# One audio-tower kernel: the order of its stages changed, and each row-broadcast issued as one transfer

## The chip, the cores and the metric

The kernel runs on one core of one Trainium2 chip. The metric is device microseconds of one execution, lower is better. Engines by their short names: PE (TensorE), DVE (VectorE), ACT (ScalarE), POOL (GpSimd), SP (SyncE, which here only issues transfers). ACT issues transfers too, from its own queue.

## The reference, cut to what matters

x is (32, 256, 64). Everything is float32.

```python
def reference(x, ...):
    # token selection: the best 204 of 256 rows of each batch, gated by their score
    scores = einsum('bnd,d->bn', x, w) + b[0]
    top_scores, top_indices = top_k(scores, 204)
    h = take_along_axis(x, top_indices[..., None], axis=1) * sigmoid(top_scores)[..., None]
    # attention of one head over D = 64, on the layer-normed rows
    n = (h - mean) / sqrt(var + 1e-5)
    q, k, v = n @ Wq.T + bq, n @ Wk.T + bk, n @ Wv.T + bv
    prob = softmax(q @ k.T / 8)          # rows with q[:, 0] == 0 or k[:, 0] == 0 give 0
    h = h + (prob @ v) @ Wo.T + bo
    # experts: all 8 are computed, 2 of them are weighted by the router
    n = (h - mean) / sqrt(var + 1e-5)                  # the tower's layer norm
    n2 = (n - mean) * rsqrt(var + 1e-5) * gamma + beta  # the router's and experts' own
    w_full = softmax of the top 2 of (n2 @ Wr + br), 0 for the others
    y = sum over e of (gelu(n2 @ W1[e] + b1[e]) @ W2[e] + b2[e]) * w_full[..., e]
    return h + y
```

## The kernel before, in words

The 32 batches go in 8 units of 4 (UNITS = 8, UB = 4). A unit is held transposed: 128 partitions are 2 halves (p = 0, 1) of 64 features, and 408 columns (C) are 2 batches of 204 rows each, in 4 groups (G) of 102 rows (Q).

Before the experts there is a loop over stages s = 0 to 7, written out by hand in the same order of stages for each engine. In stage s each engine works on several units at once: scores and selection of unit s+1 (compare, one_hot, select), the first layer norm of unit s (centre, squares, variance, var_eps, inverse_std, turn_std), attention of unit s-1 (normalise writes zT, then project, values, scores(u, 0), scores(u, 1), row_max, softmax, turn_exp), the weighted sum and its denominators for unit s-2 (attend, one_over_den, turn_den, copy_denT, copy_OT), and the second layer norm for unit s-3 (residual, centre2, squares2, variance2, var_eps2, inverse_std2, turn_std2), with normalise2 for unit s-4. Engines run their instructions in the order written and wait on semaphores, so a late operand holds everything queued behind it on that engine.

Several values are one number per row and are needed along 64 partitions. The way there is through DRAM: PE turns them into 8 partitions x 102 (L821, L834, L838), ACT copies them to SBUF (copy_stdT, copy_denT, copy_std2T), SP writes them to DRAM (write_std, write_den, write_std2: 8 rows of 408 bytes), waits for that to land, and reads them back with `spread`, each line of 408 numbers repeated over 64 partitions: rbc (reciprocal deviations, for zT), rdbc (one over the denominators, for attn on POOL), rbc2 (for uT). SP's order in a stage is write_std2, read_std2, write_scores, read_scores, write_std, write_den, read_std, read_den; read_std2, read_scores, read_std and read_den each first wait for their write to land.

After the stages come 64 expert steps k (unit n = k // 8, expert e = k % 8). PE does hidden(k), hidden(k+1), second(k-2), second(k-1); ACT does gelu(k); DVE multiplies by the router's weights (`weighted`, L1280), reading mb; POOL adds up (gather). mb holds the weights of 4 experts, 4 x 408 numbers, repeated over 64 partitions for each half; read_mix fetches them for unit n and one half of the experts from `mixd` in DRAM, 16 such fetches in all. There are 3 buffers mb. The first two fetches (unit 0) are on SP's queue; the others on ACT's, after gelu(8n-1) and gelu(8n+1) (for unit 1 after gelu(5) and gelu(7)). second(k) waits for weighted(k-2). Finished units are stored from SP, 102 partitions each (L343).

Of the kernel before, what the change touches and what calls it, by code (L numbers as in the profile page):

```python
# [6 lines left out]
def audio_tower_kernel(  # L7
# [35 lines left out]
    B, N, D = x.shape  # L43
# [9 lines left out]
    C = 2 * S  # L53
# [15 lines left out]
    with ctx:  # L69
# [199 lines left out]
        def read_mix(queue, n, half):  # L269
            queue.wait_ge(mixd_ok, 16 * (n + 1))  # L270
            if n >= MB:
                queue.wait_ge(ye_ok, NE * (n - MB + 1))
            e0, e1 = half * NE // 2, (half + 1) * NE // 2
            for i, p in enumerate(halves):
                queue.dma_start(mb[n % MB][p, e0:e1, :].rearrange("p e c -> p (e c)"),
                                mixd[n, i * NE + e0:i * NE + e1, :].rearrange("e c -> (e c)").partition_broadcast(D))\
                    .then_inc(mb_in[n % MB][half], 16)

        @block.sync
        def _(sp):  # L280
# [22 lines left out]
            def spread(dst, line, done):  # L303
                for i, p in enumerate(halves):
                    sp.dma_start(dst[p, :], line[i * G:(i + 1) * G, :].rearrange("g q -> (g q)").partition_broadcast(D))\  # L305
                        .then_inc(done, 16)

# [107 lines left out]
        def _(pool):  # L415
# [39 lines left out]
            def scale_out(u):  # L455
                pool.wait_ge(OT_ok, u + 1)
                pool.wait_ge(rd_in, 32 * (u + 1))
                if u >= 1:
                    pool.wait_ge(h1_ok, u)
                pool.tensor_tensor(attn[:, :], OT[:, :], rdbc[:, :], ALU.mult).then_inc(attn_ok, 1)  # L460
# [50 lines left out]
        def _(act):  # L511
# [149 lines left out]
            for s in range(UNITS):  # L661
# [21 lines left out]
                if (u := unit(s, 1)) is not None:  # L683
                    softmax(u, 0, [1])
                if (u := unit(s, 2)) is not None:
                    copy_denT(u)
                if (u := unit(s, 3)) is not None:
                    squares2(u)
                if s == UNITS - 1:
                    gap_tanh(0)  # L690
                if (u := unit(s, 2)) is not None:
                    copy_OT(u)
                if s == 1:
                    prepare_ffn()
                if s >= 1 and (u := unit(s, -2)) is not None:
                    exp_neg(u)
                if (u := unit(s, 1)) is not None:
                    softmax(u, 1)

# [48 lines left out]
        def _(pe):  # L748
# [225 lines left out]
            for s in range(UNITS):  # L974
# [16 lines left out]
                if (u := unit(s, 1)) is not None:  # L991
                    project(u)
                    values(u)
                variance(s)
                if (u := unit(s, 1)) is not None:
# [4 lines left out]
                if (u := unit(s, 2)) is not None:  # L1000
                    attend(u, 0)
                if s >= 1:
                    turn_std(s)
# [3 lines left out]
                if (u := unit(s, 3)) is not None:  # L1007
                    centre2(u)
                if (u := unit(s, 1)) is not None:
                    scores(u, 1)  # L1010
                if (u := unit(s, 3)) is not None:
# [62 lines left out]
        def _(dve):  # L1074
# [71 lines left out]
            def normalise(u):  # L1146
                if u == 0:
                    dve.wait_ge(rb0_ok, 1)
                else:
                    dve.wait_ge(rb_in, 32 * u)  # L1150
                if u >= 2:
                    dve.wait_ge(vp_ok, u - 1)
                    dve.wait_ge(qkp_ok, u - 1)
                dve.tensor_tensor(zT[u % 2][:, :], c_ps, rbc[:, :], ALU.mult).then_inc(z_ok, 1)  # L1154
# [45 lines left out]
            def normalise2(u):  # L1200
                dve.wait_ge(rb2_in, 32 * (u + 1))
                dve.tensor_tensor(uT[:, u, :], c2_ps, rbc2[:, :], ALU.mult).then_inc(u_ok, 1)
# [70 lines left out]
            def weighted(k):  # L1273
                n, e = divmod(k, NE)
                dve.wait_ge(yp_ok, k + 1)
                if e % (NE // 2) == 0:
                    dve.wait_ge(mb_in[n % MB][e // (NE // 2)], 32 * (n // MB + 1))
                if k >= 4:
                    dve.wait_ge(acc_ok, k - 3)
                dve.scalar_tensor_tensor(out=ye[k % 4][:, :], in0=y_ps[k % 2], scalar=b2_col[:, e:e + 1],  # L1280
                                         in1=mb[n % MB][:, e, :], op0=ALU.add, op1=ALU.mult).then_inc(ye_ok, 1)
# [28 lines left out]
            for s in range(1, UNITS):  # L1310
# [3 lines left out]
                if s >= 2 and (u := unit(s, -1)) is not None:  # L1314
                    compare(u, 0)
                if (u := unit(s, 2)) is not None:
                    one_over_den(u)
                normalise(s - 1)
                if (u := unit(s, -1)) is not None:
                    compare(u, 1)  # L1320
                if s == UNITS - 1:
                    route(0, 0)
                if (u := unit(s, 3)) is not None:
                    residual(u)
                copy_v(s - 1)
                var_eps(s)
                if s == UNITS - 1:
                    route(0, 1)
                row_max(s - 1, 0)
                if (u := unit(s, 4)) is not None:  # L1330
                    normalise2(u)
                if s == UNITS - 1:
                    route(0, 2)
                if (u := unit(s, -1)) is not None:
                    one_hot(u)
                if s == UNITS - 2:
                    dve.wait_ge(pick_ok, 2 * UNITS)
                    dve.tensor_copy(fall_s, falling[:, :]).then_inc(dve_prep, 1)
                    dve.wait_ge(dve_prep, 8)
                row_max(s - 1, 1)  # L1340
                if (u := unit(s, 3)) is not None:
# [77 lines left out]
```

## Time and profile before

| | us |
|---|---|
| median of 2 runs (lowest, highest) | 262.54 (262.01, 263.07) |
| the profiled execution | 260.55 |
| its span, first to last instruction | 258.5 |

The page says how busy each engine was over the span; PE 87%, DVE 65%, ACT 54%, POOL 46%, at a granted TensorE clock of 0.994 of full speed. The stages last from the start to about 121 us, where the last unit's zT is written, and the experts' steps from 133 us to 252 us. A number is worth only what its stretch makes of it: the stages are bound by what waits for whom, the experts by PE.

### The profile page before, as it was taken

The page shows a single profiled execution, that of the slowest core. Times are in us where ns is not written, and L with a number is a line of the kernel's source. Part 1 is how long each engine was busy: PE and PEld are TensorE (multiplying, and loading weights), DVE is VectorE, ACT ScalarE, POOL GpSimd, SP SyncE. Part 2 cuts the span into 40 slices and gives each one's busy share as a digit, 9 for nine tenths or more (in the row PEclk, how much of TensorE's full clock was granted, in tenths as well). Part 3 has the DMA queues.
Part 4 walks back from the last instruction along what each step waited for, and adds up shares of the span by engine and source line. Part 5 has one row for each costly group of instructions (what it writes and reads, how often), then busy time and mean ns, then how long its engine had stood idle before and what let it go on. Part 6 is the DMA issues. An engine that isn't in the chain of part 4 may idle for free.

```text
span 258.5 us, 5026 instructions
## 1 busy us (share of the span) xinstructions
PE 225.1 (87%) x1585; PEld 126.2 (49%) x1585; DVE 168.1 (65%) x512; ACT 139.8 (54%) x341; POOL 119.0 (46%) x112
## 2 busy tenths in 40 slices
PE   0569986979797989998989899999999999999991
PEld 0436764646465666676654253445344443444330
DVE  4997687887969787576574457284665638283353
ACT  1311384565656575747585446554566556556640
POOL 2515250434525252333023558558565636665662
PEclk9999999999999999999999999999999999999997
DMA  4246331333322320202444480572739375573911
GB/s 115 31 141 188 84 115 41 101 91 105 78 85 66 115 71 32 69 32 72 115 108 108 135 192 3 137 159 52 175 90 240 75 185 156 127 158 94 205 32 32
DMA packets 19795, 27.20 MB, mean 105 GB/s; under 512 B 5306, under 2 KB 16826, under 8 KB 19770
## 3 DMA queue, kind: packets, MB, share of 16 engines
q10 hardware_dynamic: 6256, 13.50, 21.5%
q1 hardware_dynamic: 13514, 13.38, 18.7%
q8 instruction: 13, 0.21, 0.4%
q14 instruction: 12, 0.10, 0.1%
HBM read 24.89 MB, written 1.98 MB: 104 GB/s over the span
## 4 chain that ended last, share of the span: by engine, by line
PE 58%; DVE 13%; issue 10%; DMA 6%; POOL 4%; ACT 3%; SPq 3%; ACTq 0%; DVEq 0%; POOLq 0%
PE PD L943 18%; PE PD L957 16%; PE PD L869 3%; DVE ahead L1127 3%; DMA rdbc<-rdend 3%; SPq L305 2%; PE PD L893 2%; DVE nmax L1171 2%; PE PD L810 2%; POOL rstd L447 2%; PE PD L903 2%; PE PD L919 2%; PE PD L798 2%; ACT E L596 2%; PE PD L847 2%
## 5 line engine op out<-in xcount | busy, mean ns | idle before, releaser
L635 ACT ACTIVATE hid<-PD,b_eff 128x816 f32<-128x816 f32 x64 | 56.6, 935 | 27.9 <-PE PD L943 24.7
L1280 DVE SCALAR_TENSOR_TENSOR ye<-PD,b_col,mb 128x408 f32<-128x408 f32 x64 | 40.9, 640 | 47.2 <-PE PD L957 46.4
L471 POOL TENSOR_TENSOR acc<-acc,ye 128x408 f32<-128x408 f32 x52 | 54.7, 1051 | 33.0 <-DVE ye L1280 30.4
L943 PE MATMUL PD<-uT,w_g 64*128 64x408 f32 x256 | 53.0, 530 | 0.4 <-ACT hid L635 0.4
L957 PE MATMUL PD<-hid,w_sb 128*64 128x408 f32 x256 | 51.1, 519 | 0.2 <-DVE ye L1280 0.2
L596 ACT ACTIVATE E<-PD,nmax 102x204 f32<-102x204 f32 x64 | 26.5, 422 | 21.1 <-DVE nmax L1171 21.1
L943 PEld LDWEIGHTS PD<-uT,w_g 64*128 64x128 f32 x256 | 21.9, 186 | 19.2 <-ACT hid L635 7.0
L957 PEld LDWEIGHTS PD<-hid,w_sb 128*64 128x64 f32 x256 | 15.5, 136 | 32.0 <-issue 26.7
L447 POOL TENSOR_TENSOR rstd<-veps,neg_half 102x8 f32<-102x8 f32 x8 | 13.1, 1638 | 36.4 <-DVE veps L1144 36.4
L453 POOL TENSOR_TENSOR rstd<-veps,neg_half 102x8 f32<-102x8 f32 x8 | 13.1, 1639 | 30.0 <-DVE veps L1198 30.0
L1127 DVE SCALAR_TENSOR_TENSOR ahead<-srow,score,PD 128x256 bf16<-128x256 f32 x56 | 23.4, 474 | 1.3 <-DMA srow<-scored 1.3
L1171 DVE TENSOR_REDUCE nmax<-PD 102x2 f32<-102x408 f32 x32 | 17.1, 577 | 10.8 <-PE PD L869 10.8
L798 PE MATMUL PD<-pick,X 128*64 128x204 f32 x128 | 15.8, 396 | 1.5 <-DVE pick L1136 1.5
L881 PE MATMUL PD<-ident,E 102*102 102x102 f32 x128 | 14.2, 254 | 3.4 <-ACT ET L606 2.3
L869 PE MATMUL PD<-kT,qT 64*102 64x204 f32 x128 | 15.0, 353 | 0.2 <-ACT kT L586 0.2
L1136 DVE TENSOR_TENSOR pick<-row_no,PD 128x1632 f32<-128x1632 f32 (+1 forms) x10 | 15.1, 1509 | 0.1
L810 PE MATMUL PD<-H,center 128*128 128x408 f32 x16 | 8.2, 597 | 7.9 <-DVE zT L1154 7.0
L881 PEld LDWEIGHTS PD<-ident,E 102*102 102x102 f32 x128 | 11.6, 131 | 6.4 <-ACT E L596 5.1
L893 PE MATMUL PD<-ET,v 102*64 102x204 f32 x128 | 14.4, 348 | 0.0
L606 ACT ACTIVATE ET<-PD 102x816 f32<-102x816 f32 x14 | 11.9, 851 | 3.6 <-PE PD L881 3.6
L441 POOL TENSOR_TENSOR X<-X,gate 128x512 f32<-128x512 f32 x8 | 8.3, 1042 | 11.9 <-DVE gate L1112 6.4
L471 POOL TENSOR_TENSOR acc<-H,ye 128x408 f32<-128x408 f32 x8 | 8.4, 1048 | 10.0 <-DVE ye L1280 10.0
(153 smaller groups left out, 331.8 us busy)
## 6 DMA issues: line engine op xcount, KB each, us to landing
mb<-mixd ACTq DMA_DIRECT2D x28, 408.0 KB, 5.6
srow<-scored SPq DMA_DIRECT2D x7, 512.0 KB, 3.7
rdbc<-rdend SPq DMA_DIRECT2D x16, 102.0 KB, 2.7
rbc<-rstd2d SPq DMA_DIRECT2D x16, 102.0 KB, 2.8
mb<-mixd SPq DMA_DIRECT2D x4, 408.0 KB, 5.4
X<-in_x ACTq DMA_DIRECT2D x6, 256.0 KB, 2.9
rbc<-rstdd SPq DMA_DIRECT2D x14, 102.0 KB, 2.7
out<-y SPq DMA_DIRECT2D x7, 204.0 KB
```

What stands on the lines that cost most here:

```text
L471: pool.tensor_tensor(acc[n % 4][:, :], H[:, n, :] if e == 0 else acc[n % 4][:, :], ye[k % 4][:, :], ALU.add)\
L596: last = act.activation(E[pr][:, p, qt, :], S_ps[pr][:, p, qt * S:(qt + 1) * S], ACT.Exp, bias=nmax[pr][:, p * R + qt:p * R + qt + 1], sca ...
L635: act.activation(hid[k % 4][:, :, :], hid_ps[k % 2][:, :, 0:C], ACT.Gelu, bias=b1_eff[:, e:e + 1]).then_inc(hid_ok, 1)
L798: last = pe.matmul(hT_ps[halves[p], cols(pr, 0, R)], X[:, u * UB + b, t * D:(t + 1) * D], pick[u % 2][:, b * T + t, :], start=(t == 0), st ...
L869: last = pe.matmul(S_ps[pr][:, p, qt * S:(qt + 1) * S], qT[halves[p ^ pr], pr, qt * Q:(qt + 1) * Q], kT[halves[p ^ pr], pr, :], start=True ...
L881: last = pe.transpose(ET_ps[:, p, kt * S + qt * Q:kt * S + (qt + 1) * Q], E[pr][:, p, qt, kt * Q:(kt + 1) * Q], ident[0:Q, 0:Q])
L893: last = pe.matmul(OT_ps[halves[p], cols(pr, 0, R)], v[u % 2][:, pr, kt, p, 0:D], ET[pr][:, p, kt * S:(kt + 1) * S], start=(kt == 0), stop ...
L943: last = pe.matmul(hid_ps[k % 2][:, p, 0:C], w1_g[halves[p], e, :], uT[halves[p], n, :], start=True, stop=True)
L957: last = pe.matmul(y_ps[k % 2][halves[p], :], w2_sb[:, e, :], hid[k % 4][:, p, :], start=True, stop=True)
L1127: dve.scalar_tensor_tensor(out=ahead[:, g, :], in0=line, scalar=score[u % 3][:, g:g + 1], in1=order[:, (1 - t) * P:(1 - t) * P + N], op0=A ...
L1171: dve.tensor_reduce(nmax[pr][:, p * R:(p + 1) * R], S_ps[pr][:, p, :].rearrange("q (r s) -> q r s", r=R), AX.X, ALU.max, negate=True).then ...
L1280: dve.scalar_tensor_tensor(out=ye[k % 4][:, :], in0=y_ps[k % 2], scalar=b2_col[:, e:e + 1], in1=mb[n % MB][:, e, :], op0=ALU.add, op1=ALU. ...
```

## The change

Two things are done. First, the order of some steps inside a stage is changed on three engines:

- ACT: the exponentials of the second half of the scores go ahead of copy_denT and copy_OT, with squares2 between their two parts.
- PE: variance(s) ahead of values(u); scores(u, 1) directly behind attend(u-1, 0), ahead of turn_std, attend(u-1, 1), turn_den and centre2.
- DVE: one_over_den behind normalise and compare(u, 1) (it was ahead of normalise); var_eps ahead of copy_v; row_max(s-1, 1) ahead of one_hot.

Second, `spread` and `read_mix` issue one transfer to all 128 partitions instead of two transfers to 64 each. The source is now a pattern of three dimensions: 2 halves, 64 repeats (step 0), and the run of the line. The semaphore targets go from 32 to 16 per use.

```diff
@@ read_mix
-            for i, p in enumerate(halves):
-                queue.dma_start(mb[n % MB][p, e0:e1, :].rearrange("p e c -> p (e c)"),
-                                mixd[n, i * NE + e0:i * NE + e1, :].rearrange("e c -> (e c)").partition_broadcast(D))\
-                    .then_inc(mb_in[n % MB][half], 16)
+            rows = mixd[n].rearrange("(p e) c -> p e c", p=2)[:, e0:e1, :].rearrange("p e c -> p (e c)")
+            queue.dma_start(mb[n % MB][:, e0:e1, :].rearrange("p e c -> p (e c)"),
+                            rows[:, None, :].to_broadcast([2, D, NE // 2 * C])).then_inc(mb_in[n % MB][half], 16)
@@ spread
-                for i, p in enumerate(halves):
-                    sp.dma_start(dst[p, :], line[i * G:(i + 1) * G, :].rearrange("g q -> (g q)").partition_broadcast(D))\
-                        .then_inc(done, 16)
+                rows = line.rearrange("(p g) q -> p (g q)", p=2)[:, None, :].to_broadcast([2, D, C])
+                sp.dma_start(dst[:, :], rows).then_inc(done, 16)
@@ ACT, in the loop over s
                     softmax(u, 0, [1])
+                    softmax(u, 1, [0])
+                if (u := unit(s, 3)) is not None:
+                    squares2(u)
+                if (u := unit(s, 1)) is not None:
+                    softmax(u, 1, [1])
                 if (u := unit(s, 2)) is not None:
                     copy_denT(u)
-                if (u := unit(s, 3)) is not None:
-                    squares2(u)
+                    copy_OT(u)
                 if s == UNITS - 1:
                     gap_tanh(0)
-                if (u := unit(s, 2)) is not None:
-                    copy_OT(u)
...
-                if (u := unit(s, 1)) is not None:
-                    softmax(u, 1)
@@ PE, in the loop over s
                     project(u)
+                variance(s)
+                if (u := unit(s, 1)) is not None:
                     values(u)
-                variance(s)
...
                     attend(u, 0)
+                if (u := unit(s, 1)) is not None:
+                    scores(u, 1)
                 if s >= 1:
                     turn_std(s)
...
                     centre2(u)
-                if (u := unit(s, 1)) is not None:
-                    scores(u, 1)
@@ DVE, in the loop over s
-                if (u := unit(s, 2)) is not None:
-                    one_over_den(u)
                 normalise(s - 1)
                 if (u := unit(s, -1)) is not None:
                     compare(u, 1)
+                if (u := unit(s, 2)) is not None:
+                    one_over_den(u)
...
                     residual(u)
+                var_eps(s)
                 copy_v(s - 1)
-                var_eps(s)
...
                     normalise2(u)
+                row_max(s - 1, 1)
...
-                row_max(s - 1, 1)
```

The waits on rb_in, rd_in, rb2_in and mb_in follow (16 instead of 32 per use). The code behind the loop over s is not reordered.

## Rows read from the trace of the kernel before

**Rows 1.** The page: busy time (part 1), 40 slices of PE (part 2)
```profile
PE 225.1 (87%) x1585; PEld 126.2 (49%) x1585; DVE 168.1 (65%) x512; ACT 139.8 (54%) x341; POOL 119.0 (46%) x112
...
PE   0569986979797989998989899999999999999991
```

**Rows 2.** The line that writes zT (L1154): how often, ns, first and last start
```profile
L1154 DVE TENSOR_TENSOR zT<-PD,rbc x8: 574/583/584, 27.7 to 121.3; 128x408 f32<-128x408 f32 x8
```

**Rows 3.** Timeline of one stage: start us, us, engine, line, operation [idle before]
```profile
68.41 0.58 DVE L1154 TENSOR_TENSOR zT<-PD,rbc 128x408 f32<-128x408 f32 x1
...
69.14 0.92 PE L810 MATMUL PD<-H,center 128*128 128x408 f32 x2 [1.57 <-DVE zT L1154]
...
73.65 1.07 DVE L1171 TENSOR_REDUCE nmax<-PD 102x2 f32<-102x408 f32 x2 [0.67 <-PE PD L869]
...
75.43 0.26 SPq L310 DMA_DIRECT2D rstdd<-rstdT  x1
...
76.12 0.23 ACT L561 ACTIVATE rdenT<-PD 8x102 f32<-8x102 f32 x1
...
76.74 1.09 SPq L305 DMA_DIRECT2D rbc<-rstdd  x2
...
77.65 1.07 DVE L1171 TENSOR_REDUCE nmax<-PD 102x2 f32<-102x408 f32 x2 [0.68 <-PE PD L869]
77.93 1.18 SPq L305 DMA_DIRECT2D rdbc<-rdend  x2
...
79.87 0.21 ACT L596 ACTIVATION_READ_ACCUMULATOR E<-PD,nmax 102x1 f32 x1
...
82.69 0.58 DVE L1154 TENSOR_TENSOR zT<-PD,rbc 128x408 f32<-128x408 f32 x1
```

**Rows 4.** The page, part 6: transfers by tile, median us from issue to landing
```profile
mb<-mixd ACTq DMA_DIRECT2D x28, 408.0 KB, 5.6
srow<-scored SPq DMA_DIRECT2D x7, 512.0 KB, 3.7
rdbc<-rdend SPq DMA_DIRECT2D x16, 102.0 KB, 2.7
```

**Rows 5.** DMA view, 245.5 to 250 us: one store of 102 partitions; slices, packets, queue
```profile
DMA  0132333333223344433322210000000000000000
...
DMA packets 414, 0.21 MB, mean 46 GB/s; under 512 B 6, under 2 KB 414, under 8 KB 414
...
q1 hardware_dynamic: 414, 0.21, 18.5%
```

**Rows 6.** The same view, 72 to 75.5 us: one srow transfer to 128 partitions
```profile
DMA  0000000000171929698995949446442020000000
...
DMA packets 144, 0.52 MB, mean 150 GB/s; under 512 B 16, under 2 KB 16, under 8 KB 144
...
q1 hardware_dynamic: 144, 0.52, 39.3%
```

**Rows 7.** The same view, 86.3 to 90.5 us: another srow transfer, less crowded
```profile
DMA packets 154, 0.54 MB, mean 127 GB/s; under 512 B 25, under 2 KB 25, under 8 KB 153
...
q1 hardware_dynamic: 153, 0.53, 31.0%
```

**Rows 8.** The same view, 226 to 229 us: two 64-partition mb transfers together
```profile
DMA packets 136, 0.71 MB, mean 235 GB/s; under 512 B 28, under 2 KB 28, under 8 KB 136
...
q10 hardware_dynamic: 136, 0.71, 103.7%
```

**Rows 9.** Timeline of the SP queue after the last stage: the first mb transfers
```profile
125.76 1.23 SPq L275 DMA_DIRECT2D mb<-mixd  x2
```

**Rows 10.** Chain that ended last, expert part: start us, us, what
```profile
181.89 1.52 PE PD L957 x8
...
183.59 1.57 PE PD L943 x8
...
249.72 0.65 DVE ye L1280
```

More of the change, by code:

```diff
@@ L456, in scale_out @@
                 pool.wait_ge(OT_ok, u + 1)
-                pool.wait_ge(rd_in, 32 * (u + 1))
+                pool.wait_ge(rd_in, 16 * (u + 1))
                 if u >= 1:
@@ L1149, in normalise @@
                 else:
-                    dve.wait_ge(rb_in, 32 * u)
+                    dve.wait_ge(rb_in, 16 * u)
                 if u >= 2:
@@ L1200, in normalise2 @@
             def normalise2(u):
-                dve.wait_ge(rb2_in, 32 * (u + 1))
+                dve.wait_ge(rb2_in, 16 * (u + 1))
                 dve.tensor_tensor(uT[:, u, :], c2_ps, rbc2[:, :], ALU.mult).then_inc(u_ok, 1)
@@ L1276, in weighted @@
                 if e % (NE // 2) == 0:
-                    dve.wait_ge(mb_in[n % MB][e // (NE // 2)], 32 * (n // MB + 1))
+                    dve.wait_ge(mb_in[n % MB][e // (NE // 2)], 16 * (n // MB + 1))
                 if k >= 4:
```

## The prediction, made before the changed kernel ran

> **What bounds the kernel now.** I read the page first, for where the time is: PE is busy 87% of the span, and its slices are full from the first sixth on [rows 1]. Then the experts' part in the chain that ended last: pairs of hidden (1.57 us) and second (1.52 us) follow each other without a gap down to the last four weighted products at 249.72 [rows 10]. PE bounds that part and the transfers of mb are hidden behind it. Then the stages. The eight zT run from 27.7 to 121.3 us [rows 2], seven periods of 13.4 us on average. The timeline of the one that starts at 68.41 is 14.28 us long; PE idles 1.57 us in it, waiting for zT [rows 3]. The time runs around a ring: zT, PE's projections and scores, row_max on DVE, then the rest of DVE's stage, zT again. Beside it runs a second ring, through SP: denominators copied at 76.12, spread of rbc issued at 76.74, landed about 2.7 us later [rows 3, 4]. It has slack now, since zT starts only at 82.69 [rows 3].
>
> **The reordering, by itself.** I count from a stage's zT (68.41 is 0). Row_max of the second half is at 9.24 (77.65) and that of the first at 5.24 (73.65) [rows 3]. With scores(u, 1) right behind attend, and without one_hot between, the second starts when the first (1.07) and normalise2 (about 0.6, the size of zT's product) are done: 7.0. This takes 2.2 us out of the first ring; one_hot, which filled under 2 us between them, goes back in ahead of the next compare, and one_over_den leaves the way to zT. What is left as a gain on that ring is about 0.5 us per stage (an estimate: 2.2 less one_hot's 1.8, plus part of one_over_den, less DVE's wait for variance2, which has lost the cover of scores(u, 1) and waits for squares2). But copy_denT now stands behind the exponentials of the second half. They end 2.43 us after row_max starts (77.65 to 79.87 + 0.21), so at 7.0 + 2.4 = 9.4. squares2 now sits among them: it can't start before centre2, which stands behind turn_std, attend and turn_den on PE (estimate: about 9.0), and takes 0.5 itself, some 0.9 together. So denT is copied at about 10.35 instead of 7.71 (76.12). On SP write_den stands ahead of read_std, so the spread that zT waits for goes with it: issued 0.62 behind the copy's start (76.12 to 76.74) [rows 3], at 10.97 instead of 8.33. Without squares2 (unit 0 isn't there in stage 2) it is at 10.05. variance ahead of values costs nothing: both are on PE and the scores wait for neither more than before. var_eps first gives POOL its operand earlier, but turn_std waits behind scores(u, 1), so nothing follows from it. If the spread were as quick as now, zT would start 2.8 us later, at 13.8: longer than the mean of 13.4. So the order by itself gives nothing, +2 us at most over six periods.
>
> **One transfer instead of two: the widths.** Saved is one issue of some 0.55 us (two take 1.09 [rows 3]), off PE's path except in the line above. What counts is on how many of the 16 queue engines a transfer runs. Two transfers show it. That of srow to 128 partitions: 144 packets, of which 128 are rows and 16 are under 512 bytes, one completion mark for each engine, with slices up to 9 tenths [rows 6]. The store of 102 partitions: 408 packets of data and 6 small ones, and no slice above 4 tenths, which is 6 of 16 engines [rows 5]. 6 is the greatest number up to 16 that divides 102. So the queue deals a transfer out in equal shares along its outermost dimension, which is the partitions in both cases. The new source has outermost dimension 2, then 64 repeats, then the run. Its equal shares are 2: two engines would carry 64 rows each, where each of the two old transfers put 4 rows on each of 16. No row of before has such a source, so this is inferred. The Trainium skill ("DMA: Bandwidth & Descriptors", section "Why a DMA increments its semaphore by 16 and not by 1") says it outright: the largest count up to 16 that divides the slowest dimension of both patterns, on the lowest-numbered engines. By that rule the count is 2, the stores agree (6 marks), and all such transfers share the same two engines.
>
> **The price of a row.** srow's rows have 4096 bytes. 39.3% of 16 x 3.5 us over 128 rows is 172 ns [rows 6]; the less crowded one, 31.0% of 16 x 4.2 us less 0.3 for small packets, is 160 ns, 25.6 GB/s per engine [rows 7]. Two mb transfers side by side take 103.7% of 16 x 3 us over 108 rows of 6528 bytes, 461 ns, 14 GB/s [rows 8]. Two engines crowd each other less than sixteen do, so I take 25.6 GB/s: 255 ns for a row of mb, 64 ns for one of a line (1632 bytes). Ends: 255 and 461. Nor do rows overlap on an engine: the store's packets take 18.5% of 16 x 4.5 us = 13.3 us, which is 2.2 us for each of 6 engines, and its slices are occupied for 25 of 40, 2.8 us [rows 5]. The same page ("Specifications") gives about 27 GiB/s per engine; by that a row of mb would be 225 ns and the total some 30 us less.
> A spread then takes 64 x 64 ns = 4.1 us on its two engines instead of 0.3, and lands 2.7 - 0.3 + 4.1 = 6.5 us after issue. Half a unit's mb takes 64 x 255 ns = 16.3 us and lands 18.5 after issue instead of 5.6 [rows 4].
>
> **The stages.** Stage 1 has no denominators yet, so its spread is issued 0.6 behind the 8.33 of [rows 3], since turn_std stands behind scores(u, 1): 8.9, and zT at 15.4. Stage 2: 10.05 + 6.55 = 16.6. From stage 3 on the spread of rdbc, queued on the same two engines, lands 4.1 into the next stage (it moves from the end of the other, 16.1, to 20.2, and lands 0.4 later at 20.6; less the 16.6 of that stage); attn (1.05) and residual stand ahead of var_eps, copy_v and row_max on DVE, so all that is 1.1 late: 18.6. From stage 4 on there is a second layer norm: write_std2's 8 small rows are queued behind rdbc's 64, so its spread is issued at 4.3 and lands at 10.8. normalise2 waits for it on DVE, and behind normalise2 stands the second row_max, now at 11.4. Exponentials (2.4) and the copy behind it (0.6) put read_std at 14.4 and zT at 21.0, four times. SP itself is held too, at read_scores, but gets free at 11. Sum 15.4 + 16.6 + 18.6 + 84 = 134.6 against 93.6 (121.3 - 27.7 [rows 2]): +41. The last zT is at 162.3.
>
> **The experts.** 16 halves of mb at 16.3 us are 261 us on the same two engines, against some 110 us of PE work now (64 steps, of which two take 3.09 us, with what stands between). This is now the bound. The first was issued 4.5 us after the last zT (125.76 [rows 9]). Now a spread of rstd2 is ahead of it, issued at +4.3 like the others and off the engines at +10.4; half a unit's mb ends at +26.7; write_den's small rows come behind it, and only when they have landed is the spread of rdbc issued: done at +33.2; the second half ends at +49.5; then, again after the small writes, two more spreads till +60. Only then does write_mix(1), in the same SP queue, land, and the first fetch on ACT's queue can start moving at +62.3. From there the engines are never empty: while DVE waits for a half, ACT has issued the next (gelu runs 5 steps ahead of weighted), and consuming a half takes PE 6.2 us, under 16.3. So 14 x 16.3 = 228.2, plus 2 spreads (8.2), plus 7 stores, whose 6 engines include these two, at 2.2 each (15.2). Then landing 0.4, the old tail 258.5 - 249.7 = 8.8 [rows 10], and 1.5 for the last second() and products that now stand behind the wait. 162.3 + 62.3 + 228.2 + 8.2 + 15.2 + 0.4 + 8.8 + 1.5 = 486.9. Outside the span lie 260.55 - 258.5 = 2.05 us: 489.0. The profiled execution stands 2 us below the median of 262.54, which is nothing beside this.
>
> **Rivals.** Full width: the patterns are dealt to 16 engines after all. Then a spread costs 8 rows per engine (0.5) and lands as now; the stages stand at 13.8 by the order of SP's queue (+2), stage 1 gains 0.5, mb is hidden as before: 262. Against it: the 6 marks of the store; for it: no row with a repeated inner dimension. It turns to a gain only if denT comes out earlier than I placed it, which decides at 10.97 + 2.8 = 13.8 against 13.4; 0.07. Crowded rows: two engines, at the 461 ns of rows 8: 16 x 64 x 0.206 = 211 more, 700; it is the price of 16 engines on half the partitions, so unlikely, 0.04. Overlapping rows: each engine keeps several in flight, and a row costs half: half a unit's mb 8.2, still over PE's 6.2; stages of 16 to 17, experts' fetches 114 and about 60 around them: 320. The store speaks against it; 0.04. Two engines at 25 GB/s: 0.85.
>
> **The numbers.** Low end: spreads and stores slip in without delaying mb (-24), and the stages wait only for read_std (17 instead of 21, -16): 445. High end: half-way to the crowded price (358 ns, +105): 590. That holds most of the 0.85. A measurement of this kernel tells about 2% (5 us) from no change. Slower than that: 0.93, the three narrow cases. Within it: 0.06, faster 0.01, both from full width.
>
> **What would show it.** In the changed trace: each spread with 2 small packets instead of 32; DMA slices of 1 (2 of 16) through the experts' part, where they were 3 to 9; mb landing 18 us or more after issue; DVE's L1280 waiting for mb where it waited for PE; PE idle half of each 16 us, possibly at a lower granted clock; zT waiting for rbc in every stage. The prediction is wrong if spreads keep 16 marks or land within 3 us, or if PE stays full behind the last zT.

## The result and the profile after

| | before | after |
|---|---|---|
| median, us (lowest, highest; runs) | 262.15 (259.59, 266.90; 10) | 507.52 (505.28, 515.33; 11) |
| profiled execution, its span, us | 260.55, 258.5 | 507.53, 505.4 |
| start of the first and of the last zT, us | 27.67, 121.28 | 27.59, 180.21 |
| from the last zT to the end of the span, us | 137.2 | 325.2 |

The changed kernel takes 1.942 times as long (95% interval 1.934 to 1.950). It was forecast at 489.0 us, range 445 to 590.

The page after, for what [rows 1] showed before; the last row is the mean busy share of the 16 queue engines in 40 slices:

```profile
span 505.4 us, 4993 instructions
...
PE 297.6 (59%) x1585; PEld 159.1 (31%) x1585; DVE 165.8 (33%) x512; ACT 141.0 (28%) x341; POOL 118.9 (24%) x112
...
PE   3788765769586867461376536662675374365153
DVE  6865545444342533030231231231233033031013
...
PEclk9995878866776756766588759867767767787775
DMA  3531120211101001111111111111111111111110
```

DVE, ACT and POOL are busy for as many microseconds as before; the work hasn't grown. PE has: 297.6 us against 225.1 for the same 1585 matmuls, at a granted clock that was 9 tenths or more in every slice but the last (7) and is 5 to 8 in most. The DMA row is a flat 1, 2 of 16 engines, from the middle of the stages to the end.

The waits (engine, line and what it waited for: us in all, times, longest) name the transfers in both parts:

```profile
DVE ye L1279 <- DMA mb<-mixd: 157.7, 13, 15.2
...
DVE zT L1153 <- DMA rbc<-rstdd: 36.9, 7, 7.5
PE PD L808 <- DVE zT L1153: 28.2, 7, 6.1
```

In the kernel before zT waited for its spread once, for 0.5 us, and the weighted product never for mb. The DMA view of 12 us in the middle of the experts, where nothing but mb moves (for [rows 8]):

```profile
DMA  1111111111111111111111111111111111111111
...
DMA packets 98, 0.64 MB, mean 53 GB/s; under 512 B 0, under 2 KB 0, under 8 KB 98
...
q10 hardware_dynamic: 98, 0.64, 12.7%
```

12.7% of 16 x 12 us is 24.4 us, two engines without a pause, and over 98 rows 249 ns for one of 6528 bytes, 26.2 GB/s on each engine. The chain that ended last runs through those two engines from the last stages on (start us, us, what):

```profile
191.02 18.25 DMA rdend<-rdenT
...
210.37 22.36 DMA rstd2d<-rstd2T
...
244.70 18.68 DMA mb<-mixd
...
273.77 24.41 DMA rbc<-rstd2d
...
411.82 12.61 DMA mixd<-mT
424.45 18.20 DMA mb<-mixd
442.73 0.65 DVE ye L1279
443.52 3.08 PE PD L955 x8
```

Some of the transfers in it are tiny. rdend is 8 rows of 408 bytes and takes 18.25 us: a half of mb, issued at 186.01, lies ahead of it on the engines that they share. rstd2d takes 22.36 behind the second half, issued at 209.83. These two writes and these two halves are on SP's queue. But the write of mixd, 12.61 us, is on SP's queue too, and the rows of mb that the engines move meanwhile come from ACT's (10.2% of 16 engines in the DMA view from 411.8 to 424.4, of 12.9% in all). So it is the engines that are shared, whichever queue a transfer comes from.

### The profile page after: what moved, and what is told of

It is laid out like the page before. It is cut to its first block, busy times and chain, and to the rows that moved or that the text cites. A ratio compares the mean times of both kernels' runs of the same rounds, so it can differ in the third digit from the quotient of the medians.

```text
span 505.4 us, 4993 instructions
## 1 busy us (share of the span) xinstructions
PE 297.6 (59%) x1585; PEld 159.1 (31%) x1585; DVE 165.8 (33%) x512; ACT 141.0 (28%) x341; POOL 118.9 (24%) x112
## 4 chain that ended last, share of the span: by engine, by line
DMA 67%; PE 19%; DVE 4%; issue 4%; ACT 4%; SPq 1%; POOL 0%; ACTq 0%; DVEq 0%; POOLq 0%
DMA mb<-mixd 26%; DMA mixd<-mT 13%; DMA rstd2d<-rstd2T 9%; DMA rbc<-rstd2d 8%; DMA rbc<-rstdd 6%; DMA rdend<-rdenT 4%; PE PD L955 4%; ACT E L594 2%; PE PD L867 2%; PE PD L808 2%; PE PD L856 2%; PE PD L813 2%; PE PD L796 2%; PE PD L845 1%; DMA X<-in_x 1%
## 5 line engine op out<-in xcount | busy, mean ns | idle before, releaser
L955 PE MATMUL PD<-hid,w_sb 128*64 128x408 f32 x256 | 70.7, 680 | 115.1 <-DVE ye L1279 104.3
L1279 DVE SCALAR_TENSOR_TENSOR ye<-PD,b_col,mb 128x408 f32<-128x408 f32 x64 | 40.2, 639 | 183.4 <-DMA mb<-mixd 157.7
L955 PEld LDWEIGHTS PD<-hid,w_sb 128*64 128x64 f32 x256 | 19.5, 169 | 156.8 <-issue 150.1
L941 PE MATMUL PD<-uT,w_g 64*128 64x408 f32 x256 | 65.5, 635 | 0.4 <-ACT hid L633 0.4
L941 PEld LDWEIGHTS PD<-uT,w_g 64*128 64x128 f32 x256 | 27.3, 234 | 27.8 <-issue 16.1
L458 POOL TENSOR_TENSOR attn<-OT,rdbc 128x408 f32<-128x408 f32 x8 | 8.4, 1046 | 100.3 <-issue 89.2
L901 PE MATMUL PD<-H,center 128*128 128x408 f32 x16 | 9.6, 687 | 34.7 <-DVE uT L1201 34.7
L808 PE MATMUL PD<-H,center 128*128 128x408 f32 x16 | 12.8, 903 | 29.0 <-DVE zT L1153 28.2
L1126 DVE SCALAR_TENSOR_TENSOR ahead<-srow,score,PD 128x256 bf16<-128x256 f32 x56 | 23.4, 474 | 1.5 <-DMA srow<-scored 1.5
L1190 DVE SCALAR_TENSOR_TENSOR H<-H,bo_col,attn 128x408 f32<-128x408 f32 x8 | 5.9, 739 | 53.8 <-POOL attn L458 53.8
L796 PE MATMUL PD<-pick,X 128*64 128x204 f32 x128 | 19.6, 466 | 3.8 <-DVE pick L1135 2.5
L867 PE MATMUL PD<-kT,qT 64*102 64x204 f32 x128 | 19.0, 427 | 0.3 <-DVE v L1161 0.3
L879 PE MATMUL PD<-ident,E 102*102 102x102 f32 x128 | 17.2, 287 | 3.0 <-ACT E L594 2.5
```

The costliest lines, as they stand in the source:

```text
L796: last = pe.matmul(hT_ps[halves[p], cols(pr, 0, R)], X[:, u * UB + b, t * D:(t + 1) * D], pick[u % 2][:, b * T + t, :], start=(t == 0), st ...
L808: pe.matmul(c_ps, center[:, :], H[:, u, :], start=True, stop=True).then_inc(cp_ok, 1)
L867: last = pe.matmul(S_ps[pr][:, p, qt * S:(qt + 1) * S], qT[halves[p ^ pr], pr, qt * Q:(qt + 1) * Q], kT[halves[p ^ pr], pr, :], start=True ...
L879: last = pe.transpose(ET_ps[:, p, kt * S + qt * Q:kt * S + (qt + 1) * Q], E[pr][:, p, qt, kt * Q:(kt + 1) * Q], ident[0:Q, 0:Q])
L941: last = pe.matmul(hid_ps[k % 2][:, p, 0:C], w1_g[halves[p], e, :], uT[halves[p], n, :], start=True, stop=True)
L955: last = pe.matmul(y_ps[k % 2][halves[p], :], w2_sb[:, e, :], hid[k % 4][:, p, :], start=True, stop=True)
```

## The experiments

Each starts from the changed kernel or the one before as its diff says. Medians stand beside those of the kernel before, measured along with them: 263.44 for the first group (order_only, transfers_only, two_by_two, width16), 266.33 for the second (width8, width4, lines_only, mix_only), 262.64 for the third (order_std_first, order_again, wide_flat), 265.75 for the last (price_forms).

### One half of the change at a time

**order_only**: the new order with the old pairs of transfers (`spread` and `read_mix` as before, targets of 32). **transfers_only**: the reverse.

> The new order of the stages on PE, ACT and DVE, with the old pairs of transfers to 64 partitions. My theory: nearly all of the change's 245 us are the width of the transfers, and the order by itself is worth between -1 and +2 us: 260 to 264 us, zT starting some 13.8 us apart, held by the spread of rbc, which SP issues behind the denominators' write. Rival: the order is a large part of the loss (denominators behind the second half of the exponentials): 275 us or more. Second rival: the order is a gain that the narrow transfers hide: under 257 us.

> The old order of the stages, with the new single transfers whose source pattern is 2 x 64 repeats x run. My theory: about as slow as the changed kernel, 485 to 515 us, since the fetches of mb (16 of 16 us on the same two engines) don't depend on the order. The stages may be somewhat shorter than in the changed kernel (zT 20 to 23 us apart instead of 23), since the spread of rbc is issued earlier. Rival: the two parts of the change need each other to be slow (the denominators' late copy behind narrow transfers): under 420 us.

Measured: order_only 274.32 us (265.67 to 282.46, 6 runs), +10.9, 10 above the top of what I expected; transfers_only 494.55 (494.05 to 495.04, 2 runs), +231.1, as expected (its stages take 138.7 us between the first and the last zT, the changed kernel's 152.6). So the transfers are nearly all of it, and the order seems not to be free, though six runs that lie 17 us apart say that only roughly. The same kernel was run again as **order_again**:

> The new order with the old pairs of transfers once more, beside its variant. Expected as measured before in its undisturbed runs: 264 to 268 us, 2 to 6 us above the kernel before. If the first measurement was chance, it is level with the kernel before.

272.69 us (6 runs) against 262.64: ratio 1.040 (1.034 to 1.047), a loss clear of noise and again more than expected. It lies in the stages: the first to the last zT take 103.4 us in order_only's profiled execution and 106.5 in order_again's, where the kernel before has 93.6, and what follows takes 138.1 and 135.9 against 137.2. zT waited for its spread six times, 9.2 us in all, in order_only and six times, 11.1 us, in order_again; before, once, for 0.5. In the timeline of order_only, the stage that starts at 74.28 (start us, us, engine, line, operation, idle before):

```profile
74.28 0.58 DVE L1155 TENSOR_TENSOR zT<-PD,rbc 128x408 f32<-128x408 f32 x1 [0.91 <-DMA rbc<-rstdd]
...
79.60 1.07 DVE L1172 TENSOR_REDUCE nmax<-PD 102x2 f32<-102x408 f32 x2
...
81.31 1.07 DVE L1172 TENSOR_REDUCE nmax<-PD 102x2 f32<-102x408 f32 x2
...
84.46 0.23 ACT L561 ACTIVATE rdenT<-PD 8x102 f32<-8x102 f32 x1
...
85.07 1.09 SPq L305 DMA_DIRECT2D rbc<-rstdd  x2
...
88.30 0.58 DVE L1155 TENSOR_TENSOR zT<-PD,rbc 128x408 f32<-128x408 f32 x1 [0.66 <-DMA rbc<-rstdd]
```

This is how that wait comes about. Counted from 74.28 the second row_max is at 7.03, where [rows 3] had 9.24; the first ring is 2.2 us shorter there. But rdenT is copied at 10.18 instead of 7.71, the spread is issued at 10.79 instead of 8.33, and zT waits for it, at 14.02.

**order_std_first** repairs that on SP alone:

```diff
@@ SP, in the loop over s, on top of order_only
                 if s >= 1:
                     write_std(s)
+                    read_std(s)
                 if (u := unit(s, 2)) is not None:
                     write_den(u)
-                if s >= 1:
-                    read_std(s)
```

> The new order with the old pairs, and on SP's queue read_std ahead of write_den. In the new order alone the spread of rbc is issued 10.8 us behind zT, behind the late denominators, and zT follows at 14.0 to 14.3. If that queue order is what the new order loses, the spread is issued near 8.8, zT stands where DVE's compare ends, 13.3 to 13.6 apart, the last zT near 125 instead of 131: 260 to 264 us, 4 to 7 us less than the new order alone in the same call. Rival: the loss is in what DVE or PE do (one_hot now ahead of compare, variance2 waiting for squares2): zT stays 14 us or more apart and the time doesn't move.

267.13 us (264.76 to 269.60, 6 runs), ratio to before 1.020 (1.013 to 1.027): about half of the loss comes back, 5.6 us, as expected, but it stays over the 260 to 264 that I gave it. zT now waits for its spread once, 1.2 us. The zT line of the profiled executions, first order_only's and then order_std_first's (ns; first to last start):

```profile
L1155 DVE TENSOR_TENSOR zT<-PD,rbc x8: 582/583/615, 28.3 to 131.7; 128x408 f32<-128x408 f32 x8
```

```profile
L1154 DVE TENSOR_TENSOR zT<-PD,rbc x8: 573/612/618, 28.0 to 127.9; 128x408 f32<-128x408 f32 x8
```

By periods: before, the first is 13.7 us and the other six are 79.9 together (41.38 to 121.28). order_only has 14.8 and 88.6. order_std_first has 21.0 (27.98 to 49.02) and 78.9. So with the spread out of the way the six later stages are level with the kernel before. That the new order then gains the last 1 us isn't shown: order_only and order_again, the same kernel, differ by 3.1 us in these six. In the first stage the profiled execution loses 7.3 us. There PE's operations take double, as its timeline shows (for 0.92 us at the same place in order_only, and 0.94 for the scores):

```profile
29.12 1.73 PE L809 MATMUL PD<-H,center 128*128 128x408 f32 x2
...
35.97 1.69 PE L868 MATMUL PD<-kT,qT 64*102 64x204 f32 x8
```

The moved read isn't the reason: write_den is there from stage 2 on (its first transfer is issued at 59.09), so up to that point SP's queue is the same as in order_only. Whether other executions of order_std_first have such a stage isn't known; only this one was profiled, and it is the longest of the six. What the remaining 4.5 us of its median are stays open.

### Is it the outermost dimension, or the single transfer to 128 partitions?

**two_by_two** keeps the pairs, and gives each source an outermost dimension of 2:

```diff
@@ spread (read_mix likewise, with a run of 4 * 408)
+                for i, p in enumerate(halves):
+                    rows = bass.AP(flat.tensor, flat.offset + 204 * i, [[204, 2], [0, D // 2], [1, C]])
+                    sp.dma_start(dst[p, :], rows).then_inc(done, 16)
```

> The changed kernel, but again with pairs of transfers to 64 partitions; each source pattern now has outermost dimension 2 (start 0 and start 204 numbers later), then 32 repeats, then the run. So the second 32 partitions of each half get numbers that stand 204 further on: values differ from the reference's, sizes and counts of rows don't. It tells apart what makes the change slow. If the outermost dimension of the source sets the number of engines, each transfer has 32 rows on each of two engines, two of them 64 as in the changed kernel: 490 to 520 us. Rival: it is the single transfer to 128 partitions (its size, or that it isn't split into halves): then this one is as fast as before, 260 to 265 us.

525.08 us (1 run), 5 above the range; its part behind the last zT is 343.3 us, 18 longer than in the changed kernel, and why is open. DVE waits for mb as in the changed kernel:

```profile
DVE ye L1282 <- DMA mb<-mixd: 169.4, 13, 19.3
```

Pairs don't save it. **width16**, **width8** and **width4** do the opposite: one transfer to 128 partitions, with an outermost dimension of 16, 8 and 4.

```diff
@@ read_mix (spread likewise)
+            rows = bass.AP(flat.tensor, flat.offset, [[step, w], [0, 2 * D // w], [1, NE // 2 * C]])
+            queue.dma_start(mb[n % MB][:, e0:e1, :].rearrange("p e c -> p (e c)"), rows)\
+                .then_inc(mb_in[n % MB][half], 16)
```

> The changed kernel with its single transfers to 128 partitions, but the source pattern is 16 starts x 8 repeats x run (starts 204 numbers apart in mixd, 25 in the lines), so partitions get other numbers than the reference's. If the outermost dimension sets the engines, each of 16 engines has 8 rows: a spread lands 2.5 to 3 us after issue, mb is hidden again, 258 to 264 us, as with the old pairs in the new order or up to 2 us faster. Rival: a pattern of three dimensions, or a repeat that isn't outermost, is slow whatever its counts: 400 us or more.

> The changed kernel with a source pattern of 8 starts x 16 repeats x run (other numbers than the reference's). By the outermost dimension 8 engines carry 16 rows each: mb takes 16 x 0.25 = 4.0 us of them, under PE's 6.2 us for the same four experts, so the experts' part is hidden again; spreads are 1.0 us instead of 0.3, two to three of them in line in a stage: 262 to 270 us. Rival: cost goes by the size of one transfer or by the third dimension: 400 us or more.

> The changed kernel with a source pattern of 4 starts x 32 repeats x run (other numbers than the reference's). 4 engines carry 32 rows each: mb takes 8.0 us of them against PE's 6.2 us plus what stands between, so it bounds the experts' part, but narrowly: 14 x 8.0 = 112, with spreads, stores and the start some 160 us behind the last zT; zT about 16 us apart, the last at 135 to 140: 290 to 320 us. If the price of a row rose with crowding (461 ns as in the pairs before) it would be near 400.

| outermost dimension | median, us (runs) | stage part, first to last zT | last zT to the end |
|---|---|---|---|
| 2 (the changed kernel) | 507.52 (11) | 152.6 | 325.2 |
| 4 | 392.94 (2) | 138.7 | 225.4 |
| 8 | 324.52 (2) | 122.4 | 175.8 |
| 16 | 269.79 (4) | 103.1 | 136.0 |

width16 is what order_only is, within what these runs tell: a single transfer costs nothing and saves nothing. Its 269.79 us are 6 above the range that I gave it, since I still priced the new order at nothing there. In the packets of width8's trace 8 rows of mb are in flight at once for 76 of the 140 us from 180 on, in width4's 4 rows for 105 of the 175 us from 210 on, and seldom more, so the outermost dimension is the number of engines at these counts too. Both came out 55 and 73 us above the top of what I expected, although the direction is right. width8, 276 to 289 us, then width4, 302 to 322 us:

```profile
DMA  5454343655422210000006243663376344625624
...
q10 hardware_dynamic: 149, 0.92, 28.2%
```

```profile
DMA  2122222343332243434322210302434322222222
...
q10 hardware_dynamic: 205, 1.31, 18.0%
```

28.2% of 16 x 13 us over 0.92 MB (141 rows) is 416 ns for a row of mb on 8 engines; 18.0% of 16 x 20 us over 1.31 MB (201 rows) is 287 ns on 4. I had expected about 255 on both, taking the dearer row of [rows 8] for a matter of all 16 engines crowding each other. At 416 ns a half takes 16 rows an engine, 6.7 us, just over PE's 6.2. But that isn't what bounds width8: the engines stand still in the slices of 0, and DVE waits for mb not at every half but five times, once a unit. Its wait, and the chain that ended last, for one unit:

```profile
DVE ye L1281 <- DMA mb<-mixd: 23.5, 5, 7.9
```

```profile
277.92 3.72 DMA mixd<-mT
281.66 9.55 DMA mb<-mixd
291.30 0.64 DVE ye L1281
```

It is a ring through DRAM: the router's weights of the next unit are worked out between the experts' steps, written to mixd (3.72 us) and only then read back as mb (9.55); behind that product stands the PE work that the weights after these wait for. One round takes 18.4 to 18.5 us in the chain (272.81, 291.30, 309.70). width4 has the same ring at 23.6 to 24.2 us. The kernel before, whose halves land in 5.6 us, never waits on it. So it is the time from issue to landing that counts there, dear rows with it, and I had only compared the engines' busy time with PE's. PE idles, and its granted clock falls too, to 0.88 of full speed over width8's profiled execution. The stages grew too: the last zT stands at 150.1 us in width8 and at 166.4 in width4, where I had 135 to 140 for width4. Its time lies near the 400 that I had given for rows of 461 ns, but its rows took 287: that alternative's number came out, not its reason.

### Each kind of transfer alone

**lines_only** makes only `spread` single, **mix_only** only `read_mix`; both have the new order.

> The new order, narrow single transfers for the three lines (rbc, rdbc, rbc2) alone; mb keeps its pairs to 64 partitions. My theory: the stages are as slow as in the changed kernel (zT 20 to 23 us apart, the last near 180 instead of 121), the experts' part is bound by PE again: 260 + 59 + some us for the late spreads behind the last zT: 320 to 335 us. Rival: the narrow spreads cost little once mb is out of the way: under 290 us.

> The new order, narrow single transfers for mb alone; the three lines keep their pairs. My theory: the stages are as in the new order alone (last zT near 122), the experts' part is bound by 16 fetches of 16 us on two engines: 122 + 5 + 16 x 16.1 + stores and waits of SP's queue, some 25 to 45, + 11: 420 to 445 us. Rival: with stages undisturbed the fetches start earlier and hide in part: under 400 us.

lines_only 351.16 us (350.34 to 351.98, 2 runs), its last zT at 182.0; mix_only 437.25 (431.74 to 442.77, 2 runs), its last zT at 128.9. Against order_only's profiled 269.8 the spans are 349.6, +80, and 429.7, +160; both together are +236 in the changed kernel, so they add up to within 4 us. The stages belong to the lines and the experts' part mostly to mb. mix_only is in its range. lines_only missed high by 16 us at least: DVE waits for mb only 1.9 us in it, but its part behind the last zT is 167.6 us where order_only has 138.1, and in its chain the spreads of rbc2 and the small writes ahead of them (rstd2d) take 11% and 10% of the span; I had priced the stages alone.

```profile
DVE zT L1154 <- DMA rbc<-rstdd: 37.9, 7, 7.7
...
DVE ye L1280 <- DMA mb<-mixd: 1.9, 2, 1.1
```

### What sets the price of a row

**wide_flat** repeats one and the same row for all 128 partitions, so the source's outermost dimension is 128:

```diff
@@ read_mix (spread likewise, with line[0:G])
+            rows = mixd[n, e0:e1, :].rearrange("e c -> (e c)").partition_broadcast(2 * D)
```

> The changed kernel with each line and each half of mb taken from the first half's numbers alone, repeated over all 128 partitions by one plain transfer, as srow is (the second half of the partitions gets the first half's numbers). It separates two readings of the row price: rows of mb cost 249 ns on 2 engines, but some 430 on 8 and on 16 engines. If that is how three-dimensional sources and 64-partition transfers are dealt over the partitions, rows fall to 250 to 300 ns here, as those of srow (159 ns for 4096 bytes). If it is the long row on many engines whatever the pattern, they stay at 400 ns or more. The time is little moved by it: 262 to 271 us, like 16 starts x 8 repeats, since 16 engines hide mb either way.

269.68 us (266.44 to 272.92, 2 runs), in its range and the same as order_again's 272.69 within what 2 runs tell. Its rows are cheap, though. wide_flat, 184.3 to 189 us, one half of mb, and the kernel before, 178.4 to 183.6, the same amount by a pair:

```profile
DMA packets 145, 0.85 MB, mean 181 GB/s; under 512 B 16, under 2 KB 16, under 8 KB 144
...
q10 hardware_dynamic: 144, 0.84, 51.3%
```

```profile
DMA packets 158, 0.85 MB, mean 164 GB/s; under 512 B 29, under 2 KB 29, under 8 KB 157
...
q10 hardware_dynamic: 157, 0.84, 70.7%
```

51.3% of 16 x 4.7 us over 128 rows is 301 ns with their marks; 70.7% of 16 x 5.2 us is 460. Both keep 16 engines busy, so crowding alone doesn't set the price. (At least half of wide_flat's rows took 248 ns, as on 2 engines; the others pull the mean up.) **price_forms** tries what else differs, with another form of fetch for each pair of units, on the kernel before:

```diff
@@ read_mix
+            if n < 2:
+                for p in halves:
+                    rows = bass.AP(flat.tensor, flat.offset, [[0, D], [1, NE // 2 * C]])
+                    queue.dma_start(dst[p, :], rows).then_inc(mb_in[n % MB][half], 16)
+            else:
+                w, step = {1: (16, 256), 2: (16, 16), 3: (8, 512)}[n // 2]
+                rows = bass.AP(flat.tensor, flat.offset, [[step, w], [0, 2 * D // w], [1, NE // 2 * C]])
+                queue.dma_start(dst, rows).then_inc(mb_in[n % MB][half], 16)
```

> The kernel before with its order and its spreads; only the fetches of mb differ from unit to unit (the router's weights then come from other places of mixd): units 0 and 1 by a pair of transfers to 64 partitions that both repeat the same row; units 2 and 3 by one transfer to 128 partitions with 16 starts 1024 bytes apart; units 4 and 5 the same with starts 64 bytes apart; units 6 and 7 with 8 starts 2048 bytes apart. It asks what sets the price of a row of 6528 bytes, which was about 430 ns in the kernel before and with 16 starts 816 bytes apart, but 248 ns where one row was repeated for all 128 partitions. Theory A (all engines that read one and the same row are quick, distinct rows are slow): unit 0 and 1 about 260 ns a row, the other six units about 430. Theory B (a pair in flight is slow, and starts off a multiple of 64 bytes are slow): unit 0 and 1 about 430, all others about 260. Theory C (distance: rows read at once are slow once they lie further apart than some hundred bytes): units 0 and 1 and 4 and 5 about 260, the others 430. Total 259 to 266 us in A, B and C for units 0 to 5; units 6 and 7 run on 8 engines and at 430 ns take 6.9 us a half instead of PE's 6.2, so 262 to 272.

274.72 us (1 run), 9 above before and over each range that I had given. By the DMA view of four stretches, in the order of the forms (150 to 155, 167.4 to 173, 197 to 202.8, 228.9 to 236 us):

```profile
q10 hardware_dynamic: 157, 0.87, 70.5%
```

```profile
q10 hardware_dynamic: 129, 0.82, 60.2%
```

```profile
q10 hardware_dynamic: 174, 1.03, 79.0%
```

```profile
q10 hardware_dynamic: 116, 0.76, 41.3%
```

That is 423, 429, 465 and 403 ns a row (share x 16 x stretch over MB / 6528 bytes). None of the theories holds whole: the pair that repeats the same row is dear, against A and C; starts at multiples of 64 bytes are dear too, against B. Cheap were only one transfer that repeats one row on 16 engines, and the sources on 2 engines and, nearly so, on 4.

## Why the prediction was right, and where its sizes were off

**The mechanism was right.** The outermost dimension sets the number of engines: 2 gives 2 in one transfer or two (the changed kernel, two_by_two), and 16 gives the time of order_only (width16). The trace after has what was named: slices of 1, L1279 waiting for mb, halves of mb 18.2 to 21.2 us from issue to landing in the chain, where 18.5 was forecast (the last, behind the half ahead of it, 34.7), PE's clock down. By the rule that the Trainium skill states ("DMA: Bandwidth & Descriptors", section "Why a DMA increments its semaphore by 16 and not by 1") the count is 2, and the trace agrees: 12.7% of 16 engines is 2.03.

**The price of a row was right at this width**: 255 ns forecast, 249 measured. The figure of the Trainium skill ("DMA: Bandwidth & Descriptors", section "Specifications"), about 27 GiB/s an engine, gives an estimate of 225 ns; the trace has 11% more.

**The experts' part was right in its sum**: 324.6 us forecast from the last zT to the end (486.9 - 162.3), 325.2 measured. That it came so close is luck in part. ACT's first fetch was to be able to move at +62.3 and was issued at +64.5 (244.70 - 180.21), 2 us late; 14 halves at 249 ns a row instead of 255 are 5 us less; what makes up the rest wasn't worked out. The forecast left out the ring through mixd, the router's weights written out and read back, which the chain runs through once a unit (the write of 12.61 us at 411.82). It costs little or nothing here: from 244.7 to 442.7 the rows of mb alone are 11.3% of 16 engines, 90% of two, and spreads, stores and small writes come on top, so the two engines are all but full meanwhile.

**The mis-sized term is the stages**: +41 us forecast, +59 measured (180.2 against 121.3); the difference of 17.9 is all but 0.6 of the miss of 18.5. The zT were to come at 27.7, 43.1, 59.7, 78.3, 99.3, 120.3, 141.3, 162.3 and came at 27.6, 43.8, 66.6, 86.9, 110.6, 134.0, 156.8, 180.2. Two things were missing. First, PE's clock. The trace after, by stages 0-1, 2, 3 and 7 (stretch, us, busy us and count of PE, PEld, DVE, ACT, POOL, granted clock, DMA share, GB/s):

```profile
27.60:43.80 16.20, 12.68 (x100) 9.22 (x99) 11.34 (x35) 8.58 (x26) 3.91 (x3) 0.79 0.26 79
43.80:66.60 22.80, 15.23 (x101) 10.26 (x101) 10.17 (x33) 8.07 (x27) 3.90 (x3) 0.72 0.15 45
66.60:86.90 20.30, 13.95 (x112) 9.00 (x112) 10.76 (x35) 8.71 (x29) 6.55 (x5) 0.84 0.16 49
...
156.80:180.20 23.40, 18.22 (x115) 13.59 (x115) 9.49 (x32) 7.70 (x27) 4.31 (x3) 0.65 0.09 29
```

In the stage from 43.8 PE works part of the time at the lower of its levels of 1.2 and 2.4 GHz, and does so right behind zT, where it had idled for 2.21 us and where everything waits for it:

```profile
44.57 1.70 PE L808 MATMUL PD<-H,center 128*128 128x408 f32 x2 [2.21 <-DVE zT L1153]
...
53.12 1.07 DVE L1170 TENSOR_REDUCE nmax<-PD 102x2 f32<-102x408 f32 x2 [0.85 <-PE PD L867]
...
58.05 0.23 ACT L559 ACTIVATE rdenT<-PD 8x102 f32<-8x102 f32 x1
...
58.67 0.54 SPq L304 DMA_DIRECT2D rbc<-rstdd  x1
...
66.60 0.58 DVE L1153 TENSOR_TENSOR zT<-PD,rbc 128x408 f32<-128x408 f32 x1 [5.71 <-DMA rbc<-rstdd]
```

The centring takes 1.70 us where [rows 3] has 0.92; the first row_max is at 9.28 behind zT where they have 5.24; the spread is issued at 14.83 where I had 10.05. I took PE's durations at full clock into a schedule that leaves PE idle. Second, the spread: I had 6.5 us from issue to landing and it took 7.93 here (58.67 to 66.60) and 7.48 later (126.50 to 133.98). I hadn't counted what else is on the same engines. The DMA view names it: from 58.6 to 66.7 a load of x from ACT's queue, issued at 60.46, puts its packets of 512 bytes (500 packets on that queue, 15.1% of 16 engines) among the spread's rows; from 126.5 to 134 there are three packets of instructions (2.8% of 16 engines over 7.5 us, 3.4 us in all) and write_den's and write_std2's small rows. How much each of them costs was not taken apart. In the stage that starts at 110.57 both show: the spread of rbc is issued at 15.93 instead of 14.4 and lands 1.0 later than it should, 2.4 of 23.4 - 21.0.

**The order by itself was under-sized.** I had put denT at 10.35, the spread at 10.97, zT at 13.8, and the runs give 10.18, 10.79 and 14.02. But I compared with the mean period of 13.4 and said +2 us. The mean hid that the stages before weren't equal: 12.75, 14.28, 14.28, 13.28, 12.76 and 12.55. The new ring of 14.0 us costs nothing against the two long ones and 0.7 to 1.5 against the four short ones, 4.7 in all. A lower clock comes on top: with a second stage of 16.9 us at a granted clock of 0.80 the six make +8.7 in order_only; in order_again, with a last one of 18.25 us at 0.75, they make +11.8. Without the spread behind write_den they make -1.0 (order_std_first), and zT hardly waits for it, so what the order cost in these stages came through SP's queue, as far as one profiled execution of each can tell. The first row_max to the second is shorter, as forecast (7.03 against 9.24), but that the kernel gains by it isn't shown.

**Rivals.** Full width falls (width16 against the changed kernel), the crowded price and overlapping rows too (249 ns). On 8 engines, though, rows cost 416 ns, so my reason against the crowded price, that it belonged to 16 engines on half the partitions, was wrong, and only its result held.

**Small slips of the working.** By the terms named for them the ends of the range come to 449 and 594, not 445 and 590, and the row shown in [rows 5] has 23 occupied slices, 2.6 us, not 25. Neither changes anything.

No kernel here beats the one before. The new order with read_std ahead of write_den is 2.0% behind it.

## What to carry to other kernels

A repeated source is dealt out along its outermost dimension: before two transfers are put into one, count that dimension, since [2 halves, 64 repeats, run] moves the same bytes on 2 engines where two transfers of [64 repeats, run] use 16, and small writes that share those engines, from whatever queue, then wait behind it for 10 to 20 us. When a change makes PE wait, part of its matmuls are to be priced at the lower clock, as here, where their mean granted clock fell from 0.994 to 0.746. Where values go out to DRAM and come back, compare the whole round, from write to landing, with the period, and not only the engines' busy time. And where a ring becomes longer than another, compare it with each stage's period and not with their mean.

## What the runs showed of the hardware that I had not expected

- The price of a row of 6528 bytes from DRAM to one partition isn't set by the total rate: 249 ns on 2 engines, 287 on 4, 416 on 8, some 420 to 465 on 16, and 301 on 16 where a single transfer repeats one row. Eight engines at 416 ns move 126 GB/s in all, about half of what sixteen do at much the same price. What sets it stays open.
- In the first stage of order_std_first PE's pairs of matmuls of 408 columns took 1.7 us where they take 0.9 elsewhere, while the granted clock of that stretch read full speed:

```profile
28.00:43.00 15.00, 13.85 (x71) 10.53 (x72) 5.76 (x17) 3.96 (x14) 2.87 (x2) 1.00 0.15 54
```

  13.85 us busy for 71 matmuls, where order_only has 10.90 for 103. The durations show half the rate, and they are right: the same doubling stands at the start of the kernel before, where the centring at 18.43 took 1.73 us and the one at 28.40 took 0.92, and the clock column reads 1.00 over both. The trace's own records of the clock begin only at 26.7 us there, and at 48.5 in order_std_first; ahead of the first record the column reads full speed whatever the clock was. So PE ran at the lower level of 1.2 GHz from its start until its clock first rose, and in this one execution that was some 22 us later. Why it rose late is open. At the start of a trace go by the durations.
- A write of 8 rows of 408 bytes took 18.25 us from issue to landing behind one half of mb on its queue.
